# A fused recurrent and attention kernel on one core: the next lot's first normalisation made inside the attention quarters, weights in six chunks, the output projection in two pairs

## The edit

The first normalisation, modulation and split of lot s+1 move from the tail of lot s into its attention quarters 1 (transposes, norm), 2 (modulation) and 3 (split); its token buffer `x0_tok` is doubled for that. The weights come in chunks of 1 MB (q, k or v of a quarter, half of an MLP layer) in a ring of six, loaded in the order of use. The output projection of a quarter is issued in two pairs of heads with layer 2's attend (`attend2`) between them. At the start of a lot all four heads of quarter 0, the values and the scores come ahead of layer 2's normalised input and of its q and k projection (`project2`), which moves behind the first head of quarter 1; on VectorE `sum_squares` moves behind quarter 0's softmax. In the tail `leave2` (layer 2's transposes back to features) moves behind the first MLP product, and `attend2` of the last quarter is no longer halved around the transposes of y. The numbers of matmuls, evictions and vector instructions per lot stay as they were, but for the counters of the old weight units.

```diff
+def chunk_table():
+
+    order = [(0, "q", 0), (0, "k", 0)]
+    for s in range(LOTS):
+        order += [(s, "v", 0)]
+        for q in range(1, QUADS):
+            order += [(s, n, q) for n in ("q", "k", "v")]
+        order += [(s, "f1", 0), (s, "f2", 0)]
+        if s + 1 < LOTS:
+            order += [(s + 1, "q", 0), (s + 1, "k", 0)]
+        order += [(s, "f1", 1), (s, "f2", 1)]
+    return order
...
+        x0_of = [view(f"x0_tok{i}", at, 1024).rearrange("p (g d) -> p g d", g=G) for i, at in enumerate((0, 19520))]
...
+            def next_chunk(*key):
+                n = CHUNK_AT[key]
+                if n >= CHUNKS:
+                    chunk_done(n - CHUNKS)
+                    chunk(n)
 
...
+                if s > 0:
+                    for key in (("k", 1), ("v", 1), ("q", 2), ("k", 2)):
+                        next_chunk(s, *key)
+                else:
+                    next_chunk(s, "q", 2)
+                    next_chunk(s, "k", 2)
+                for key in (("v", 2), ("q", 3), ("k", 3), ("v", 3)):
+                    next_chunk(s, *key)
                 sp.wait_ge(oT_used.sem, oT_used.at(s, 1))
                 unit_out(1)
-                unit(3)
+                next_chunk(s, "f1", 0)
+                next_chunk(s, "f2", 0)
+                if not last:
+                    next_chunk(s + 1, "q", 0)
                 sp.wait_ge(oT_used.sem, oT_used.at(s, 2))
                 unit_out(2)
-                unit_half(0)
+                if not last:
+                    next_chunk(s + 1, "k", 0)
+                next_chunk(s, "f1", 1)
+                next_chunk(s, "f2", 1)
                 sp.wait_ge(oT_used.sem, oT_used.at(s, 3))
                 unit_out(3)
-                ring1.wait_filled(sp, s, "o", H - 1)
-                unit_half(1)
                 if not last:
                     sp.wait_ge(y_ready.sem, y_ready.at(s, 1))
                     unit_out(0)
-                    sp.wait_ge(f2_used.sem, f2_used.at(s, HALF))
-                    unit(0)
-
-            lot_units(0, True, False)
-            for s in range(1, LOTS - 1):
-                lot_units(s, False, False)
...
                     for c in range(C):
                         at = h % 2 * D + c * P
                         last = sum_split(y_bank[c], lambda n: w_out[:, h // 2, n, at:at + P], lambda n: split[:, h, n, :],
                                          q == 0 and h == 0, q == QUADS - 1 and h == QUAD - 1)
-                last.then_inc((oT_used if q < QUADS - 1 else y_ready).sem, 1)
+                if QUAD - 1 in heads:
+                    last.then_inc((oT_used if q < QUADS - 1 else y_ready).sem, 1)
 
...
+            def mlp(s, r):
+
...
+                    mm(banks[m][:, :], w[:, 1, 0, m * P:(m + 1) * P], xm2_low[:, 1, :], start=False, stop=True).then_inc(ring1.filled_sem, 1)
+                if r is not None:
+                    leave2(r)
...
-                if ahead is not None:
-                    lead_tokens(ahead)
-                for m in range(2, HALF):
-                    second_layer(s, m)
...
-                for m in range(HALF, 2 * HALF):
-                    ps = begin(ring1, s, "h", m)
+                w = chunk_of(s, "f1", 1)
+                for m in range(HALF):
+                    ps = begin(ring1, s, "h", HALF + m)
...
+                        last = sum_split(ps, lambda n: w[:, c, n, m * P:(m + 1) * P], lambda k: (xm2_low if k else xm2_high)[:, c, :], c == 0, c == C - 1)
                     last.then_inc(ring1.filled_sem, 1)
...
                 for m in range(HALF, 2 * HALF):
                     second_layer(s, m)
...
-            def lot(s, r, ahead):
+            def lot(s, r):
 
                 second = r is not None
-                pe.wait_ge(mod_ready.sem, mod_ready.at(s, C))
-                q_and_k(s, 0, range(1))
+                q_and_k(s, 0)
                 if second:
                     to_tokens(ring2, r, "f", yT, yT_ready, r, C)
-                q_and_k(s, 0, range(1, QUAD))
+                values(s, 0)
+                scores(s, 0)
                 if second:
                     to_features(ring2, r, "m3", xn3, xn3_ready, r, 0)
-                values(s, 0)
+                q_and_k(s, 1, range(1))
                 if second:
                     pe.wait_ge(mod3_ready.sem, mod3_ready.at(r, C))
                     project2(r)
+                q_and_k(s, 1, range(1, QUAD))
                 for q in range(QUADS):
-                    scores(s, q)
-                    if second and q > 0:
-                        attend2(r, q - 1)
                     if q > 0:
-                        project_out(s, q - 1)
-                    if second and q > 0:
-                        project_out2(r, q - 1)
-                    if q < QUADS - 1:
-                        q_and_k(s, q + 1)
+                        scores(s, q)
+                        project_out(s, q - 1, (0, 1))
+                        if second:
+                            attend2(r, q - 1)
+                        project_out(s, q - 1, (2, 3))
+                        if second:
+                            project_out2(r, q - 1)
+                        if q == 1 and s + 1 < LOTS:
+                            lead_tokens(s + 1)
+                        if q == 2 and s + 1 < LOTS:
+                            lead_features(s + 1)
+                        if q < QUADS - 1:
+                            q_and_k(s, q + 1)
                     if second:
                         turn2(r, q)
                         values2(r, q)
@@ -1001,25 +1081,19 @@
                         values(s, q + 1)
 
                 project_out(s, QUADS - 1)
-                if second:
-                    attend2(r, QUADS - 1, range(1))
                 to_tokens(ring1, s, "y", yT, yT_ready, s, 0)
                 if second:
-                    attend2(r, QUADS - 1, range(1, C))
+                    attend2(r, QUADS - 1)
...
+            def lot(s, r):
+                second, lead_on = r is not None, s + 1 < LOTS
+                q_and_k(s, 0)
+                values(s, 0)
                 for q in range(QUADS):
-                    if s is not None:
-                        exps(prob, (ring1.emptied_sem["dve"], ring1.emptied(s, "s", q)), exp_ready, DH1)
-                    if r is not None and q > 0:
+                    if q == 0:
+                        q_and_k(s, 1, range(1))
+                    exps(prob, (ring1.emptied_sem["dve"], ring1.emptied(s, "s", q)), exp_ready, DH1)
+                    if q == 0:
+                        if second:
+                            project2(r)
+                        q_and_k(s, 1, range(1, QUAD))
+                    if q == 1 and lead_on:
+                        stage(s + 1)
+                    if q == 3 and lead_on:
+                        lead_high(s + 1)
+                    if second and q > 0:
                         outputs2(r, q - 1)
-                    if s is not None:
-                        if q < QUADS - 1:
-                            q_and_k(s, q + 1)
-                        else:
-                            outputs(s, q)
...
+            def lead_norm(s):
                 ring1.wait_emptied(dve, s - 1, "xin", 1)
-                normalise(s, 0, x0_tok)
...
+            def lead_mod(s):
+                modulate(ring1, s - 1, "m1", xm_sum, s, SCALE1, SHIFT1, xm_ready)
+
+            def lead_low(s):
                 for c in range(C):
                     dve.wait_ge(xm_high_ready.sem, xm_high_ready.at(s, c + 1))
                     dve.tensor_tensor(xm_low[:, c, :], xm_sum[:, c, :], xm_high[:, c, :].bitcast(F32), ALU.subtract).then_inc(mod_ready.sem, 1)
@@ -1545,49 +1612,62 @@
                 ps = ring_of(r).wait_filled(dve, r, "w", g)
...
+
+                    shifted(ring1, s, q, 0, prob, one)
+                    shares(s, q, 0, prob, exp_ready, probT_ready, one, last_turned)
+                    if second:
+                        if q == 0:
+                            sum_squares(r)
                         norm_heads(r, q)
                         if q > 0:
                             add_out2(r, q - 1)
+                    if lead_on:
+                        if q == 1:
+                            lead_norm(s + 1)
+                        if q == 2:
+                            lead_mod(s + 1)
+                        if q == 3:
+                            lead_low(s + 1)
+                    if second:
                         widen(r, q)
                         lower_outputs(s, q, (0, 1))
...
+                normalise(s, x_tok, spread_ready, rstd_ready, xn_ready, last_added)
+                modulate_split(s)
+                for m in range(2 * HALF):
+                    lower_hidden(s, m)
+                gate(s, 1, "ffn_b2", GATE2)
```

More of the change, by code:

```diff
@@ L119, in link, with first_fills, qk @@
         self.eng.wait_ge(self.sem, self.base + self.k)
[L122 to L130, removed]
+def first_fills(s):
+    def qk(q, heads):
```

(193 more changed lines are left out.)

232 lines of the change are left out of this document (90 added, 142 removed).

## What the kernel has to compute

```python
x = x + gru(cond, x)                                  # 32 sequential steps
# layer 1
shift1, scale1, gate1, shift2, scale2, gate2 = split(cond @ ada_w + ada_b)
x1 = ln(x) * (1 + scale1) + shift1
q, k, v = split(x1 @ qkv_w + qkv_b)                   # 16 heads of 128
y = x + gate1 * (softmax(q k^T / sqrt(128)) v @ out_w + out_b)
x2 = ln(y) * (1 + scale2) + shift2
x = x + y + gate2 * (gelu(x2 @ ffn_w1 + ffn_b1) @ ffn_w2 + ffn_b2)
# layer 2
xn = rms(x) * g * (1 + scale) + shift                 # 16 heads of 16
o = softmax(rms(q) rms(k)^T / 4) v                    # q, k, v of xn @ W_qkv
x = x + o + o @ W_out
x = x + runge_kutta_net(cond, x)                      # 32 sequential steps
```

## Baseline

| | before |
|---|---|
| median of 3 runs | 1921.63 us (1921.15 to 1924.22) |
| profiled execution, own time / span | 1924.63 / 1922.9 us |
| TensorE matmul busy (PE) | 1778.7 us, 93% |
| VectorE busy (DVE) | 1195.4 us, 62% |
| ScalarE busy (ACT) | 851.7 us, 44% |
| GpSimd busy (POOL) | 384.6 us, 20% |
| mean granted TensorE clock | 0.962 of full speed |
| busy share of the 16 DMA engines, lots in the middle | 0.32 |

### Profiler output for the unedited kernel

One profiled execution on the slowest core, in us unless ns is written; L12 is line 12 of the kernel. 1 busy time (PEld: TensorE's weight loads), 2 busy tenths in 40 slices (PEclk: granted clock), 3 DMA queues, 4 the chain that ended last, 5 costly groups with the idle time before them and its releaser, 6 DMA issues.

```text
span 1922.9 us, 36646 instructions
## 1 busy us (share of the span) xinstructions
PE 1778.7 (93%) x15111; PEld 1489.7 (77%) x15111; DVE 1195.4 (62%) x2671; ACT 851.7 (44%) x1853; POOL 384.6 (20%) x276
## 2 busy tenths in 40 slices
PE   6999799799999989999998999899999985699998
PEld 6999688678778767777786788678778763599998
DVE  3444333664856675676557566754856665688888
ACT  2355443353354345334443543453354331277776
POOL 0146300040013004001400310040013004034333
PEclk9999899899899989999999999999899997699999
DMA  7148533323233133233222423323233120000000
GB/s 284 50 160 318 199 154 123 127 103 154 88 132 154 70 150 132 111 132 132 109 111 88 195 92 110 127 115 154 88 132 154 67 74 1 1 18 18 18 18 23
DMA packets 37823, 215.71 MB, mean 112 GB/s; under 512 B 3660, under 2 KB 11560, under 8 KB 23336
## 3 DMA queue, kind: packets, MB, share of 16 engines
q1 hardware_dynamic: 37672, 213.58, 29.0%
HBM read 188.01 MB, written 25.56 MB: 111 GB/s over the span
## 4 chain that ended last, share of the span: by engine, by line
PE 65%; DVE 18%; issue 8%; POOL 5%; ACT 1%; DMA 1%; SPq 0%; POOLq 0%; DVEq 0%; ACTq 0%
PE bank L773 22%; PE bank L826 14%; PE bank L810 6%; DVE arena L1488 5%; PE bank L722 4%; PE bank L712 4%; PE bank L893 3%; POOL arena L648 2%; DVE split L1460 2%; PE bank L914 2%; PE bank L763 2%; PE bank L939 1%; PE bank L906 1%; PE bank L930 1%; PE bank L752 1%
## 5 line engine op out<-in xcount | busy, mean ns | idle before, releaser
L773 PE MATMUL bank<-xm_high,w_ring 128*128 128x512 f32 x1024 | 328.6, 396 | 4.0 <-DVE xm_low L1517 4.0
L1126 ACT ACTIVATE arena<-bank,col 128x512 f32<-128x512 f32 x256 | 175.8, 689 | 280.1 <-PE bank L773 280.1
L596 POOL TENSOR_TENSOR rstd<-spread,minus_half 128x4 f32<-128x4 f32 x24 | 24.3, 1013 | 1056.4 <-DVE spread L1423 904.7
L773 PEld LDWEIGHTS bank<-xm_high,w_ring 128*128 128x128 f32 x1024 | 193.3, 189 | 45.1 <-DVE xm_low L1517 4.4
L773 PE MATMUL bank<-xm_low,w_ring 128*128 128x512 f32 x512 | 200.2, 391 | 0.0
L596 POOL TENSOR_TENSOR rstd<-ss,minus_half 128x32 f32<-128x32 f32 x32 | 172.8, 5429 | 109.7 <-DVE ss L1523 109.7
L826 PE MATMUL bank<-split,w_out 128*128 128x512 f32 x768 | 184.2, 395 | 1.4 <-issue 1.4
L1488 DVE STREAM_TRANSPOSE arena<-arena 32x512 f32<-32x512 f32 x256 | 180.0, 703 | 4.8
L826 PEld LDWEIGHTS bank<-split,w_out 128*128 128x128 f32 x768 | 141.7, 188 | 39.2 <-issue 9.9
L773 PE MATMUL bank<-w_ring,xm_high 128*128 128x512 f32 x512 | 161.4, 396 | 0.0
L1126 ACT ACTIVATE arena<-bank 128x512 f32<-128x512 f32 x176 | 104.2, 597 | 125.4 <-PE bank L773 78.1
(11 more groups left out here) (153 smaller groups left out, 3274.5 us busy)
## 6 DMA issues: line engine op xcount, KB each, us to landing
w_ring<-w_parts SPq DMA_DIRECT2D x46, 2048.0 KB, 7.9
w_out<-w_parts SPq DMA_DIRECT2D x32, 1024.0 KB, 4.9
w_ring<-w_parts SPq DMA_DIRECT2D x30, 1024.0 KB, 10.2
w_parts<-split SPq DMA_DIRECT2D x40, 512.0 KB, 3.0
arena<-in_L_cond_qkv_w SPq DMA_DIRECT2D x12, 512.0 KB, 9.3
w_ring<-w_parts SPq DMA_DIRECT2D x12, 512.0 KB, 6.7
arena<-in_x SPq DMA_DIRECT2D x4, 1024.0 KB, 8.3
out_x<-arena SPq DMA_DIRECT2D x32, 128.0 KB, 1.7
```

Source lines behind the costliest of these rows:

```text
L596: pool.tensor_tensor(dst, src, minus_half[:, 0:n], ALU.pow).then_inc(dst_ready.sem, 1)
L773: last = mm(ps[:, :], narrow(c, n), wide(c, w), start=((c, n, w) == (0, 0, 0)), stop=((c, n, w) == last_pass))
L1126: act.activation(dst, ps[:, 0:width], func, **kw).then_inc(ring.emptied_sem["act"], 1)
```

## Expected

PE was taken to set the pace in the lots. From 1921.6 us, 10 us of attend2's waits came off and 2 us for a late project2 came on: 1913.6 us, predicted as 1914 us, 8 times in 10 within 1903 to 1926.

## Measured

The kernel now needs 0.65% more time.

| | before | after |
|---|---|---|
| median of 5 runs | 1921.63 us | 1934.52 us (1933.96 to 1938.13) |
| ratio to before, 95% interval | | 1.0065, 1.0051 to 1.0080 |
| span of the profiled execution | 1922.9 us | 1932.8 us |
| PE / DVE / ACT / POOL busy | 1778.7 / 1195.4 / 851.7 / 384.6 us | 1782.5 / 1191.0 / 846.1 / 386.3 us |
| mean granted TensorE clock | 0.962 | 0.961 |

The engines do the same work; what changed is where PE stands still and at what clock it runs. First the waits of PE over three lots after the change (700 to 1240 us), as in the earlier trace rows: who waited for whom, total, times, longest.

The account below looks back on a forecast made before the run.

Parts of the forecast that it names:

- the forecast's sum: Whole kernel: 1921.6 us less 10 us for attend2's waits plus 2 us for the late project2, giving 1913.6 us.
- the tail's waits: Tail: second normalisation (6.1 us over three lots) and first low parts (5.6 us over four waits) hang on unchanged VectorE chains.
- chunks in the order of use: Weight loads: they buy no time by themselves, since none of PE's listed waits ends on a weight transfer.
- the earlier lead: Next lot's first normalisation and transposes, moved out of the tail: buys no time, PE's work per lot stays the same.
- The next lot's transposes: Tail to quarters: 1.03 us of token transposes on PE only change their place.
- the waits of attend2: Quarters: waits for the softmax's transposes, 1.4 us a lot outside the tail, vanish behind half an output projection; 10 us saved.
- The new order at the start of a lot: Layer 2's input is transposed behind four heads instead of one; estimated cost 0.3 us a lot, 2 us in all.
- The wait that the forecast named for it: Start of a lot: project2 (6.87 us) may wait for its normalisation, 0.3 us a lot.
- The way to a slower kernel that the forecast named: Quarter 3: VectorE finishes widening and transposes later, project2 stalls too; 1.5 us more a lot, 1932 us; slower 0.18.

## Afterwards

### Why the prediction was wrong

The forecast was 1914 us, 0.4% faster, with 1903 to 1926 us as its range; the kernel took 1934.5 us, 0.65% slower. The main cause is one small move that the forecast's sum did not contain: layer 2's eight transposes back to features (leave2) went from ahead of the first MLP product to behind it. With those alone put back, and all else of the change kept, the kernel took 1916.0 us, 0.26% faster than before (ratio 0.9974, 0.9965 to 0.9984). The move thus costs some 18 us (18.6 us by the medians, 17.5 us by the ratios), more than the whole loss of 12.9 us.

**The step that failed.** The forecast said that the tail's waits hang on VectorE chains that stay as they are, and put the move of leave2 at nothing. The instructions of these chains did stay; what ran beside and ahead of them did not. The move costs in two ways, each shown by an experiment of its own:

- *GpSimd meets VectorE at a worse place.* The end of leave2 releases GpSimd's doubling of x (the addition that begins layer 2's next input), 2.4 us long. Behind the product it fell on VectorE's low parts of the hidden layer: one took 2.33 us instead of 0.69 us, and PE, with nothing else to do, waited some 1.2 us for it in each lot. With the doubling held until those parts were made, all took 0.69 us, the stretch from the second MLP product to the next lot fell by 10 us over the seven lots, and the kernel took 1927.5 us. Before, the same meeting cost PE 0.35 us in one lot of the middle, since it had eight matmuls to run during it. The Trainium skill (SBUF — State Buffer, section "SBUF: two separate sides") says that a VectorE instruction with two inputs in SBUF and a GpSimd instruction that reads SBUF take a shared pair of ports as a whole, and that the other one is blocked until the first is done. The trace agrees: 2.33 us for 0.69 us when GpSimd was first, and a doubling of 2.63 us for 2.39 us when VectorE was.
- *The first MLP product runs in part at 1.2 GHz.* Over seven lots the granted clock stood at half for 58 us in the tails, before and after. Before, 54 us of it lay ahead of the product, where PE runs short transposes and waits, and 3.8 us in the product. After, 25.3 us lay in the product. There PE was busy for only 1.4 us of the last 3.6 us ahead of the product in one lot of the middle, instead of 3.7 us of 4.1. The matmuls of the product with leave2 behind them took 7.2 us at full clock and 10.1 us at a mean of 0.70, 62.4 us over the seven lots. Eight transposes without use in the old place, leave2 still behind the product, brought this to 53.2 us, with 5.8 us at half clock, and the kernel from 1934.5 to 1923.4 us. The Trainium skill (TensorE: Matmul & The Clock Gate, section "What's actually happening") says that the throttled state is the default and that activity releases it. The trace agrees in that PE's work ahead of the product decides at which clock it runs: over all kernels measured, none of the 35 lots with eight transposes right ahead of the product had more than 1.9 us of half clock in it, and 20 of the 21 lots without had 3 us or more. Why the half clock ends early in one lot and late in another of the same kernel is not settled.

**What held.** In the lots the traces put no wait of PE down to a weight transfer, before or after, as the forecast had said. That chunks in the order of use and the earlier lead bring nothing by themselves was not tested alone. With leave2 and the start of a lot both put back, the kernel was 0.50% (9.6 us) under before, and the pairs account for 7.9 us of that. The next lot's transposes only changed place: with leave2 back, the end of the tail is 12.0 us shorter over seven lots, and the quarters are 7.8 us longer. Issuing the output projection in two pairs was put at 10 us by the waits of attend2; with leave2 back, undoing the pairs cost 0.41%, 7.9 us, and 9.4 us of waits for attend2 came back. Without leave2's move the sum (1913.6 us) would have been off by 2 to 3 us only.

**What was mis-sized.** The new order at the start of a lot was put at 0.3 us a lot, 2 us. In one lot of the trace it took 0.85 us (38.24 us for 37.39 us up to the first turn of layer 2's heads). Put back beside leave2 it gave 3.2 us by the medians, 1916.0 to 1912.8 us, and 4.6 us by the ratios; put back alone it gave nothing that can be told from zero. The wait that the forecast named for it, of layer 2's q and k projection for its normalisation, does not occur in these lots. PE waits instead behind that projection, once a lot, for ScalarE to empty a bank (total, times, longest):

```profile
PE bank L849 <- ACT arena L1200: 2.7, 7, 0.5
```

**The way to a slower kernel that the forecast named** did not come: it saw the danger in quarter 3, where VectorE's extra work would delay the transposes. In a lot in the middle that quarter took 23.44 us, 23.75 us before.

### What to carry to other kernels

When a short block moves on an engine's queue, ask whom its end releases: a free engine starts at once on what hung on it, and that can meet another engine on its critical chain. And work that sits in a wait is not idle filling when matmuls follow. Here eight transposes ahead of a product kept most of the half clock out of it, so price a move out of such a gap by the matmuls behind it at half clock. A diff of many parts is best priced part by part, the smallest moves too; here the one that no sentence of the forecast named outweighed all the others.

### What the runs showed of the hardware that was not expected

A GpSimd addition of 128x1024 elements (2.39 us) stretched a VectorE instruction of 0.69 us to 2.33 to 2.86 us in each of the seven lots, before and after. The stretched instruction ended about 0.55 us after GpSimd's, whether it had started 0.09 us or 0.86 us behind it: as if it had stood still until GpSimd was done, and not as if it had run more slowly. And more work made the kernel faster: eight transposes a lot (0.8 us) whose result is thrown away saved 11 us, by the clock of the 24 matmuls and eight transposes behind them.
